# Keys of the first cross-attention made half of the channels at a time, and the self-attention turned into two passes

**Trace summary.** How to read it: one execution, slowest core, us unless ns; L and a number is a source line. 1 busy time by engine, 2 the same in 40 slices (tenths; PEclk the granted TensorE clock), 3 DMA queues, 4 the chain that set the end, 5 groups by cost and what they waited for, 6 DMA issues and landing times.

```text
span 2109.8 us, 41027 instructions
## 1 busy us (share of the span) xinstructions
PE 1969.9 (93%) x14188; PEld 1290.5 (61%) x14188; DVE 1415.7 (67%) x1973; ACT 1295.7 (61%) x2133; POOL 1168.9 (55%) x1145
## 2 busy tenths in 40 slices
PE   7899999799997668999999999999999999987888
PEld 3555555455554544677666677677766677665856
DVE  5577764688867955777767767657767767755513
ACT  4377775377774933766767667656767667654211
POOL 5778886688880000757667566556657566571000
PEclk9899999999997669999999999999999999997659
DMA  8633235744402731000000000200000000002000
GB/s 308 173 65 62 51 97 205 199 90 104 94 12 90 238 129 40 9 9 7 5 2 7 7 7 19 69 8 9 7 0 7 7 7 7 0 1 99 1 0 10
DMA packets 57172, 119.44 MB, mean 57 GB/s; under 512 B 7645, under 2 KB 35568, under 8 KB 51312
## 3 DMA queue, kind: packets, MB, share of 16 engines
q1 hardware_dynamic: 57074, 118.19, 19.5%
HBM read 95.89 MB, written 22.28 MB: 56 GB/s over the span
## 4 chain that ended last, share of the span: by engine, by line
PE 78%; POOL 6%; DVE 4%; issue 4%; ACT 3%; DMA 1%; SPq 0%; ACTq 0%; POOLq 0%; DVEq 0%
PE proj_bank L1261 23%; PE turn_bank L1350 12%; PE score_bank L1337 7%; PE proj_bank L1337 4%; PE proj_bank L1150 4%; PE score_bank L1110 3%; POOL RK L678 3%; PE turn_bank L1135 2%; PE turn_bank L1130 2%; PE score_bank L1212 2%; POOL RK L693 1%; POOL RK L685 1%; PE score_bank L1378 1%; PE score_bank L1453 1%; PE proj_bank L1135 1%
## 5 line engine op out<-in xcount | busy, mean ns | idle before, releaser
L737 POOL TENSOR_TENSOR RV<-RV,RS 128x512 f32<-128x512 f32 x480 | 613.2, 1277 | 67.0 <-ACT RS L921 29.9
L1855 DVE TENSOR_TENSOR RS<-RS,turn_bank 128x1024 f32<-128x1024 f32 (+1 forms) x288 | 314.0, 1156 | 56.2 <-PE turn_bank L1281 56.2
L737 POOL TENSOR_TENSOR RV<-RS 128x512 f32<-128x512 f32 x32 | 41.1, 1284 | 511.6 <-ACT RS L921 511.6
L921 ACT ACTIVATE RS<-RS 128x1024 f32<-128x1024 f32 (+1 forms) x288 | 288.8, 1003 | 5.3 <-DVE RS L1855 4.5
L1350 PE MATMUL turn_bank<-RS,RV 128*64 128x256 f32 x2176 | 257.0, 385 | 7.0 <-DVE OA L1844 7.0
L1261 PE MATMUL proj_bank<-RK,RX 128*128 128x128 f32 x2048 | 240.7, 276 | 1.1 <-issue 1.1
L1261 PEld LDWEIGHTS proj_bank<-RK,RX 128*128 128x128 f32 x2048 | 236.1, 192 | 9.0 <-issue 7.3
L962 ACT ACTIVATE RS<-score_bank 128x1024 f32<-128x1024 f32 x192 | 179.4, 952 | 101.1 <-DVE WA L1832 51.0
L1261 PE MATMUL proj_bank<-RX,RK 128*64 128x512 f32 x1024 | 230.3, 592 | 2.0 <-ACT RK L909 1.2
L678 POOL TENSOR_TENSOR RK<-RK 128x256 f32<-128x256 f32 (+3 forms) x309 | 190.6, 617 | 55.5 <-POOL RK L678 37.1
L1830 DVE TENSOR_TENSOR WA<-score_bank,WA 128x1024 f32<-128x1024 f32 (+1 forms) x160 | 178.9, 1118 | 62.7 <-PE score_bank L1337 57.1
(11 more groups left out here) (279 smaller groups left out, 3377.1 us busy)
## 6 DMA issues: line engine op xcount, KB each, us to landing
RX<-ctx_dram SPq DMA_DIRECT2D x32, 512.0 KB, 5.0
RS<-key_parts SPq DMA_DIRECT2D x32, 384.0 KB, 4.9
RX<-ctxT_dram SPq DMA_DIRECT2D x8, 1024.0 KB, 10.0
RS<-mask_dram SPq DMA_DIRECT2D x8, 1024.0 KB, 7.0
RS<-key_parts SPq DMA_DIRECT2D x32, 256.0 KB, 4.8
RS<-maskT_dram SPq DMA_DIRECT2D x8, 1024.0 KB, 6.2
context_normed<-RX SPq DMA_DIRECT2D x16, 512.0 KB, 3.8
RX<-context_normed SPq DMA_DIRECT2D x16, 512.0 KB, 7.2
```

The lines of the kernel that those rows point to most:

```text
L737: pool.tensor_tensor(acc[:, u, :], bank_c(u, 0) if n == 1 else acc[:, u, :], bank_c(u, n), ALU.add)\
L921: act.activation(e, e, ACT.Exp).then_inc(c_exp, 1)
L1855: dve.tensor_tensor(x, x, TP[0][:, S:2 * S].unsqueeze(1).broadcast_to(list(x.shape)), ALU.add)\
```

**Timings so far.**

| | us |
|---|---|
| median of three runs | 2114.39 (2112.65 to 2114.75) |
| the profiled execution, its own time | 2111.63 |
| its span in the trace | 2109.8 |

**Computes.**

```python
def _L0_xattn_ref(query, key, value, mask, ...):      # query: normed x; key, value: the context; 16 heads of 16
    q, k, v = _proj(query, Wq, bq), _proj(key, Wk, bk), _proj(value, Wv, bv)
    scores = jnp.einsum('bhqd,bhkd->bhqk', q, k) / jnp.sqrt(jnp.float32(D_K))
    scores = jnp.where(mask[:, None, :, :] == 0, jnp.float32(NEG_INF), scores)
    x = jnp.einsum('bhqk,bhkd->bhqd', jax.nn.softmax(scores, axis=-1), v)
    ...
def _L1_attn_ref(x, Wq, bq, Wk, bk, Wv, bv, Wo, bo):  # 16 query heads of 16, in 4 groups that share a key and value head
    ...
    scores = jnp.einsum('bghqd,bgkd->bghqk', q, k) / jnp.sqrt(jnp.float32(D_H))
    upper = (i - CONTEXT_LEN)[:, None] >= j[None, :]   # CONTEXT_LEN 128, i and j run over 256
    lower = i[:, None] < j[None, :]
    att = jax.nn.softmax(jnp.where(upper | lower, jnp.float32(-1000000000.0), scores), axis=-1)
    out = jnp.einsum('bghqk,bgkd->bghqd', att, v)
    ...
    return out @ Wo + bo
x = x + _L0_xattn_ref(_layernorm(x), ctx, ctx, mask, ...)
x = x + _L0_attn_ref(_layernorm(x), ...)               # a linear recurrence
x = x + _L0_ffn_ref(_layernorm(x), ...)
x = x + _L1_xattn_ref(ctx, _layernorm(x), ...)         # 16 heads of 64 over 4096 + 256 keys
x = x + _L1_attn_ref(_layernorm(x), ...)
x = x + _L1_ffn_ref(_layernorm(x), ...)
```

**Patch.** In the first cross-attention the 16 key steps take the first half of the channels for all 4096 keys, then the second half; the staging area is four places instead of two pairs; a store follows every second step, and queries and keys of the first heads are loaded between the stores. The maximum scores of head 0 stand from the fifth value step on, and mask pieces 2 and 3 are converted inside the key steps.

The self-attention is done in two passes of eight steps (four query heads by one batch each; head g of the four sits in rows 32g to 32g+31, with 16 of 32 rows used). The first pass makes masked scores for the maxima alone: a bf16 matmul puts the mask into the bank, matmuls of 32 rows add the scores, VectorE reduces them straight out of PSUM. The maxima are turned by TensorE and added into a spare row of the queries. The second pass makes the scores again with keys along the partitions and the maximum already taken off; ScalarE exponentiates two heads at a time out of PSUM, and TensorE weighs the values, the sums coming from a column of ones. The spread of the queries on GpSimd and ScalarE, the transposes and their copies fall away. The weights lie in RS instead of RX, with zero columns for the spread, and the output projection has four parts of 128 rows instead of two.

The diff, cut to its core. In the self-attention removed lines are left out, as the functions of before stand above.

```diff
 QK_IN = 6 * 16
 KEY_SLOTS = 4
 MAX_STEPS = 8
-FIRST_MAX_AT = 7
-PIECE_AT = {4: 0, 6: 1, 14: 2}
+FIRST_MAX_AT = 4
+PIECE_AT = {4: 0, 6: 1, 13: 2, 15: 3}
 PIECE_ASKED = {2: 2, 3: 3}
+NPQ = NPK // 2
+PLACES = 4
 TURNED_PIECES = {1: 4, 3: 5, 5: 6, 7: 7}
 EXP_STEPS = 16
 MAX_AT = {1: (1,), 2: (2,), 4: (3,), 5: (4,), 7: (5,), 8: (6,), 10: (7,)}
...
         identb = QR[:, 0:64].bitcast(BF16)
         msplit = QR[:, 64:96].bitcast(BF16).rearrange("p (t c) -> p t c", t=QT)
         QD, QX = QR[:, 0:S], QR[:, S:2 * S]
-        parts = [v.bitcast(BF16).rearrange("p (m g k) -> p m g k", m=DC, g=3)
-                 for v in (RK[:, 4096:7168], OA[:, 0:12, :].rearrange("p h k -> p (h k)"))]
-
-        def part(i, e, g):
-            return parts[i % 2][:, e % 2, g, e // 2 * 512:e // 2 * 512 + 512]
+        parts = [v.bitcast(BF16).rearrange("p (g k) -> p g k", g=3)
+                 for v in (RK[:, 4096:5632], RK[:, 5632:7168], OA[:, 0:6, :].rearrange("p h k -> p (h k)"),
+                           OA[:, 6:12, :].rearrange("p h k -> p (h k)"))]
+
+        def part(j, g):
+            return parts[j // 2 % PLACES][:, g, j % 2 * 512:j % 2 * 512 + 512]
+
         qparts = PT[:, 0:3, :].rearrange("p a k -> p (a k)").bitcast(BF16).rearrange("p (m g k) -> p m g k", m=DC, g=3)
         rest = RK[:, 7168:8192].rearrange("p (s k) -> p s k", s=2)
...
+        swq = RS[:, 0:1024].rearrange("p (c n) -> p c n", c=DC)
+        swk = RS[:, 1024:1280].rearrange("p (c n) -> p c n", c=DC)
+        swv = RS[:, 1280:1536].rearrange("p (c n) -> p c n", c=DC)
+        swo = RS[:, 1536:2560].rearrange("p (m n) -> p m n", m=4)
+        sbv = RS[0:1, 2560:2688]
+        sbo = RS[0:1, 2688:3200]
+        smask = RS[:, 3200:3584]
+        smask_q, smask_k = smask[:, 0:192].bitcast(BF16), smask[:, 192:384].bitcast(BF16)
+        sel32 = RS[:, 3584:3712]
+        sident = RS[:, 3712:3776].bitcast(BF16)
+        sQ1 = RS[:, 3776:5824].rearrange("p (m k) -> p m k", m=4)
+        sQ2 = RS[:, 5824:7872].rearrange("p (m k) -> p m k", m=4)
+        sK = RS[:, 7872:8384]
+        sV = RS[:, 8384:8896].rearrange("p (t d) -> p t d", t=NT4)
+        smx = RS[:, 8896:10944].rearrange("p (m t c) -> p m t c", m=4, t=NT4)
+        sP = RS[:, 10944:14016].rearrange("p (s g k) -> p s g k", s=2, g=4)
+        sOT = RS[:, 14016:16064].rearrange("p (m k) -> p m k", m=4)
+        srec = RS[:, 16064:16576]
+        SA = ([S0, S1, S2_, OP], [*TP, *PJ])
+        SW = [[w[:, :].rearrange("p (j k) -> p j k", j=2) for w in ws] for ws in ((WIDE0, WIDE1), (TPW, WIDE2))]
+        SX, SO, SY = TP[0], TP[1], PJ
+        S_STEPS = [(m, b) for m in range(4) for b in range(B)]
...
@@ -502,40 +485,46 @@
                     .then_inc(scan_in, 16)
                 sp.dma_start(kB[:, bass.ds(TAU - 1 + b, 1), :, :], a["BC"][bass.ds(b, 1), :, :, :]
                              .rearrange("b p h n -> p b h n")).then_inc(scan_in, 16)
-                for i in range(NPK // 4):
-                    for m in range(DC):
-                        if i * DC + m in PIECE_ASKED:
-                            mask_piece(PIECE_ASKED[i * DC + m])
-                        sp.wait_ge(kp_l, b * NPK + i * 4 + DC + m + 1 + 2)
-                        sp.dma_start(key_parts[bass.ds(b, 1), m, :, :, bass.ds(i * 1024, 1024)]
-                                     .rearrange("b g p k -> p (b g) k"), parts[i % 2][:, m, :, :]).then_inc(kp_d[i % 2][m], 16)
-                if b == 0:
-                    sp.wait_ge(qa_d, 32)
-                for m in range(DC):
-                    for s_ in range(2):
-                        sp.wait_ge(kp_d[s_][m], 16 * (2 * b + 2))
-
-                def head_in(h, u):
-
-                    row = (h % 8) * 16
-                    half = h // 8
+
+                def queries_in(h, u):
+
+                    for n, (lo, hi) in enumerate(((0, 3), (0, 2), (0, 1))):
+                        p0, p1 = (0, 48, 80)[n], (48, 80, 96)[n]
+                        sp.dma_start(qryS[p0:p1, u, :],
+                                     qry_parts[bass.ds(h // 8, 1), n:n + 1, bass.ds(h % 8 * 16, 16), bass.ds(b * S, S)]
+                                     .rearrange("m g p k -> p (m g) k").broadcast_to([16, hi, S])).then_inc(ks_in[u], 16)
+
+                def keys_in(h, u):
+
                     for n, (lo, hi) in enumerate(((0, 3), (0, 2), (0, 1))):
                         p0, p1 = (0, 48, 80)[n], (48, 80, 96)[n]
                         sp.dma_start(keyS[p0:p1, u, :],
-                                     key_parts[bass.ds(b, 1), bass.ds(half, 1), lo:hi, bass.ds(row, 16), :]
+                                     key_parts[bass.ds(b, 1), bass.ds(h // 8, 1), lo:hi, bass.ds(h % 8 * 16, 16), :]
                                      .rearrange("a m g p k -> p (a m g) k")).then_inc(ks_in[u], 16)
-                        sp.dma_start(qryS[p0:p1, u, :],
-                                     qry_parts[bass.ds(half, 1), n:n + 1, bass.ds(row, 16), bass.ds(b * S, S)]
-                                     .rearrange("m g p k -> p (m g) k").broadcast_to([16, hi, S])).then_inc(ks_in[u], 16)
-
-                head_in(0, 0)
+
+                for q in range(NPQ):
+                    if q in PIECE_ASKED:
+                        mask_piece(PIECE_ASKED[q])
+                    sp.wait_ge(kp_l, b * NPK + 2 * q + 2 + 2)
+                    sp.dma_start(key_parts[bass.ds(b, 1), q // 4, :, :, bass.ds(q % 4 * 1024, 1024)]
+                                 .rearrange("b g p k -> p (b g) k"), parts[q % PLACES]).then_inc(kp_d[q % PLACES], 16)
+                    if b == 0 and q == 1:
+                        sp.wait_ge(qa_d, 32)
+                    if 1 <= q <= KEY_SLOTS:
+                        queries_in(q - 1, q - 1)
+                    if q == 5:
+                        for k in range(PLACES):
+                            sp.wait_ge(kp_d[k], 16 * (2 * b + 1))
+                    if 5 <= q <= 6:
+                        keys_in(q - 5, q - 5)
                 mask_piece(4)
                 mask_piece(5)
-                head_in(1, 1)
+                keys_in(2, 2)
                 mask_piece(6)
                 mask_piece(7)
-                for h in range(2, KEY_SLOTS):
-                    head_in(h, h)
+                keys_in(3, 3)
+                for k in range(PLACES):
+                    sp.wait_ge(kp_d[k], 16 * (2 * b + 2))
                 load(BOR, "bo", sela_in)
                 if b == B - 1:
                     sp.wait_ge(pja_out, b * NPJ + RING + NPJ)
...
                         pool.wait_ge(kp_m, b * NPK + i * 4 + e + 1)
                         pool.sem_inc(waited, 1)
-                        pool.tensor_tensor(part(i, e, 2), rest[:, e % 2, :], part(i, e, 1), ALU.subtract)\
+                        pool.tensor_tensor(part(4 * i + e, 2), rest[:, e % 2, :], part(4 * i + e, 1), ALU.subtract)\
                             .then_inc(kp_l, 1)
 
                 made = [TAP_END[b - 1] if b else 0]
...
 
+            pool.wait_ge(pa_x, QT * 2 * B)
+            pool.tensor_copy(sident, ident[:, :]).then_inc(s_set, 1)
+            pool.memset(smx, 0.0).then_inc(s_set, 1)
 
 
         @block.scalar
...
@@ -784,14 +772,14 @@
                 for i in range(NPK // 4):
                     def high(e):
                         act.wait_ge(kp_mm, b * NPK + i * 4 + e + 1)
-                        if e < DC and b * 2 + i // 2:
-                            act.wait_ge(kp_d[i % 2][e], (b * 2 + i // 2) * 16)
-                        act.activation(part(i, e, 0), RB[e][:, :], ACT.Identity,
-                                       bias=cols[:, C_BK + e % 2:C_BK + e % 2 + 1]).then_inc(kp_h, 1)
+                        if e % 2 == 0 and b * 2 + i // 2:
+                            act.wait_ge(kp_d[(2 * i + e // 2) % PLACES], (b * 2 + i // 2) * 16)
+                        act.activation(part(4 * i + e, 0), RB[e][:, :], ACT.Identity,
+                                       bias=cols[:, C_BK + i // 2:C_BK + i // 2 + 1]).then_inc(kp_h, 1)
 
                     def middle(e):
                         act.wait_ge(kp_r, b * NPK + i * 4 + e + 1 + 4)
-                        act.activation(part(i, e, 1), rest[:, e % 2, :], ACT.Copy).then_inc(kp_m, 1)
+                        act.activation(part(4 * i + e, 1), rest[:, e % 2, :], ACT.Copy).then_inc(kp_m, 1)
 
                     high(0)
                     high(1)
@@ -832,6 +820,8 @@
                     if not last:
                         maxima_rows(h + 1, (u + 1) % KEY_SLOTS)
 
+                for k in range(PLACES):
+                    act.wait_ge(kp_d[k], 16 * (2 * b + 2))
                 maxima_rows(0, 0)
                 for h in range(KEY_SLOTS):
                     exps(h, h, first=(h == 0))
...
+            act.wait_ge(skv_mm, 1 + NT4)
+            act.activation(sV.rearrange("p t d -> p (t d)"), PJ[1][:, :], ACT.Copy).then_inc(skv_out, 1)
+
+            def self_out(m):
+                act.wait_ge(s_pv, B * m + B)
```

(186 more changed lines are left out.)

129 lines of the change are left out of this document (18 added, 111 removed).

**Forecast.** It took the key stores' round trip in the first cross-attention and a nearly always busy TensorE in the self-attention as bounds: 2114.4 - 14 - 34 = 2066 us, range 2042 to 2090 us.

**After the run.** Change in run time: -1.7%.

| | before | after |
|---|---|---|
| median, us | 2113.52 (2111.35 to 2114.75) | 2077.89 (2070.43 to 2080.66) |
| the profiled execution, its own time | 2111.63 | 2070.43 |
| its span in the trace | 2109.8 | 2068.5 |
| TensorE busy, us | 1969.9 | 1934.6 |
| granted clock, mean | 0.944 | 0.960 |

The ratio is 0.9825, with a 95% interval of 0.9808 to 0.9841: 35.6 us faster. The executions of the changed kernel lie 10 us apart, those of the kernel before 3 us, and the profiled one is the fastest.

What follows compares the result with a forecast made beforehand.

Steps and rivals of the forecast that it cites:

- The keys, forecast at 14 us: First cross-attention: storing channel half 0 first saves the 6.66 us wait and part of the maxima tail; term -14 us.
- near 7 us a batch: First cross-attention: about 7 us gained in each batch, not more, because key and mask transfers keep DMA engines 0.82 busy.
- The self-attention, forecast at 34 us: Self-attention: 119 us falls to 85 us with transposes and 16-column weighings removed; term -34 us.
- Side by side, as forecast: Self-attention scores: four heads in row groups take a quarter of 31.6 us, 8 us a pass, in two passes.
- VectorE's maxima are covered by the scores: Self-attention, first pass: VectorE's maxima, about 15 us, are hidden under the scores.
- 87 us of TensorE's work: Self-attention: TensorE's new work at the clock of before; less waiting and a slightly better clock give 85 us.
- The strongest way to the other side: Row groups not overlapping (24 us more each pass), key gain lost to DMA queue, 8 us waits between passes: 2136 us.

**Why the prediction was right in size and where its steps were off.**

**What caused the measured outcome.** The kernel became 35.6 us faster (2113.52 to 2077.89 us), and the two halves of the change did it separately: the two-pass self-attention alone gave 23.0 us (2090.18 against 2113.22), the new order of keys, stores and loads alone 12.6 us (2100.63 against 2113.22). The main cause is the first, and what fell in it is the time that TensorE spends at its lower clock. Behind the first projection of the self-attention TensorE was busy for 104.5 us before, and for 77.6 and 83.7 us in two traces of the changed kernel. Multiplied by the mean granted clocks of these stretches, 0.67, 0.90 and 0.84, each is 70 us of work at full clock. This is an estimate, and it rests on groups of instructions that took 0.80 and 0.44 us at a granted clock of 1.00 and 1.52 and 0.93 us at 0.50. So the transposes and the 16-column weighings went away, but as much other work came in their place: the second set of scores, the masks by matmul, the wider projections. The time got shorter because the stage is at 1.2 GHz for about 18 and 30 us where it was for about 79 us. That the scores of several heads lie side by side in the array keeps the work from growing: with every score matmul taking all 128 rows TensorE had 89 us of work at full clock, and the kernel took 2090.75 us, 16.3 us more than the changed kernel beside it. Even that kernel was 22.5 us faster than before, about 10 us more than the keys give. Why the new stage is granted the higher clock no run shows.

**The keys, forecast at 14 us, gained 12.6.** The forecast said that TensorE waits for the stores of all keys and their way back, and that storing one half of the channels first hides the way back behind the second half. The wait did go: the maximum scores of batch 1 start at 355.57 us instead of 376.10. But the way back was half of the matter in the first batch: of the 8.2 us there about 4 are less waiting, and about 4 come from a granted clock of 0.97 instead of 0.86 between 50 and 100 us, which the forecast had no term for. The higher clock may itself follow from the shorter wait; no run separates the two. It was said that the gain would stay near 7 us a batch because transfers keep the DMA engines busy; it was 8.2 and 5.3 us in the first trace, and 2.1 to 6.7 us in the second batch over the six traces with the new order. The bound was named in general, and the trace names it in particular: the maxima stop for a piece of the turned mask, which took 12.05 us to land in batch 1 and left TensorE 4.19 us idle, and the maxima of the next head then stop for a context tile (4.37 us).

**The self-attention, forecast at 34 us, gained 23.0 alone, and 23.5 to 29.6 in the traces of the changed kernel.** This is the term that was mis-sized. The forecast had 85 us for 119.25 us; two traces show 88.9 and 95.0 us. Three steps of it were off.

- *Side by side, as forecast, but not by four in both passes.* The forecast took a quarter of the time for the scores of either pass, 8 us each. In the first pass four heads are issued together, and eight matmuls take 0.91 us where they took 2.62 with all 128 rows for each: 2.9 times faster, 7.3 us for the pass. The page "TensorE: Matmul & The Clock Gate" of the Trainium skill, section "Why this matters for your kernels", gives 3.07 times for four tiles of 32 rows and 512 columns. The traces here agree closely, with 2.9 times for matmuls of 128 and 256 columns. In the second pass the kernel issues two heads together, and half a step takes 0.85 us where it took 1.31 with all 128 rows: 1.5 times, 13.6 us for the sixteen half steps at full clock. The forecast took fours where the kernel has pairs (`for g in (2 * w, 2 * w + 1)`): 5.6 us.
- *VectorE's waits.* The forecast said that VectorE's maxima are covered by the scores, and had no term for the reciprocals of the sums. In the first pass VectorE is busy 15.11 of 15.17 us and TensorE 11.63, so TensorE waits. At the end of the second pass three reciprocals of 3.37 us stand on the chain. With a copy in their place the kernel took 2066.87 us, about 10 us less: 8.0 us on the chain, and 1.8 us because the last part of the output projection then ran at 1.00 instead of 0.50. The old kernel normalised by reciprocals of 16 values a row; the new one takes them of 512 columns four times. In all TensorE is idle 11.3 us behind the first projection.
- *The amount of work and the clock.* The forecast added up 87 us of TensorE's work at the clock of before, and took a slightly better clock and less waiting for 2 us. At the mean of 0.67 in that stage, 87 us are 58 us at full clock; the traces show 70. So the work was set about 12 us too low at full clock, about 17 us at the clock of before. And the clock was no small matter: at a mean of 0.90 and 0.84 it made the same work 27 and 21 us shorter. These are estimates, worked out from busy times and mean clocks.

That the sum of 2066 us missed by 12 us only is in good part luck. In the first trace 87 us, with 17.3 us of work and 11.3 us of idle time that were not in it, less 26.7 us for a clock that was not foreseen, make 88.9 us. The forecast of 85 us came near this although each of the three was missed. Had the new stage kept the clock of before, the same sum would be about 116 us, and the self-attention would have gained some 4 us of its 34. The gain, 1.75%, is clear of noise but small: where 2% is asked of a change before it is called faster, this one counts as the same, an outcome to which the forecast gave a chance of 0.03.

The length of the stretch at 1.2 GHz behind the first pass differs between executions of the same program: some 7 us in one trace (stage 96.0 us), some 20 us in another (stage 102.1 us). These 6 us are part of why executions of the changed kernel lie 10 us apart. Filling the waits ahead of this stretch with useless matmuls did not remove it: the fall came one half step later and lasted some 17 us, and the kernel took 2078.10 us.

**The strongest way to the other side did not come.** It needed row groups that do not overlap, the key gain lost to the DMA queue, and exposed waits; the first two are contradicted by 0.91 against 2.62 us and by the 12.6 us of the keys alone, and the third came true in kind: TensorE is idle for 11.3 us behind the first projection, 2 us of it between the passes.

**What stays open.** The largest question is why the new stage is granted the higher clock for most of its time and the old one is not; the mean was 0.67 in both kernels that have the old stage, and 0.81 to 0.92 in all that have the new one, 0.92 where the scores do not overlap. It is also open what makes the clock fall behind the first pass, and how long it stays down. The page "TensorE: Matmul & The Clock Gate" of the Trainium skill, section "HAM oscillation — how this bites in real kernels", puts falls of the clock in a matmul kernel to waits for DMA between bursts of matmuls; here no DMA stands in that wait, and the fall came also after a stretch of 16 us with TensorE busy for 15.55 of them, so waits at this place are not the whole of it. Not placed either are the 3 us by which both halves together gained more than the sum of each alone (38.7 against 35.6 us, each with an interval of about 4 us).

**What to carry to other kernels.**

When matmuls have only 16 or 32 rows of contraction, count how many row groups the order of issue really puts next to each other: four heads in a row gave 2.9 times, pairs 1.5 times, in the same kernel. When the busy time of TensorE falls, multiply it by the granted clock before work that went away is named as the cause; here the work stayed at 70 us at full clock while busy time fell by 21 to 27 us. When a reduction moves out of SBUF copies into a transposed layout, list what the other engines now do on wide tiles; four reciprocals of 512 columns cost about 10 us here and no count of TensorE's work shows them. When a wait for a round trip through DRAM is taken away, look for the next transfer that the same engines wait for: here a mask piece took back 4.19 us of TensorE's time in one batch.

**What the runs showed of the hardware.**

- The reciprocal of a 128x512 f32 tile on VectorE took 3358 ns, the multiplication of the same size 691 ns, 4.9 times less. The page "VectorE: DVE Perf Modes" of the Trainium skill, section "First, the fixed hardware budget", says that a reciprocal is an iterative divide with a repeat count of 8; the trace fits a long operation, 4.9 times the multiplication, though the reciprocal here reads PSUM and the multiplication SBUF.
- Row groups overlap for f32 matmuls too: eight matmuls of four heads (384 columns a head) in 0.91 us side by side, 2.62 us in turn.
- With TensorE busy 16.00 of 16.00 us the granted clock stayed at 0.50; a full TensorE does not bring the clock back at once. The same program left the lower level after about 7 us in one execution and after about 20 us in another.
- Eight instructions of the output projection took 1.99 us at a granted clock of 1.00 and 3.80 us at 0.50. Ahead of the slow ones TensorE had waited 4.2 us for a reciprocal and a multiplication; with a copy for the reciprocal it waited 1.5 us, and the clock stayed at 1.00.
